# Loads of a transformer layer in one queue in order of need, with the second norm split and the fillers of attention re-placed

## What was changed

Six things are changed. (1) x tiles, both reloads of the table and the first loads of `wo`, `pk` and the bias rows are issued by GpSimd, at places given in the plan (`LB`, `LE`, `XL`, `LW`); SyncE keeps the spreading of the table, the sums and the rest. (2) The table row is held four times side by side, so that the spreading writes pieces of 3,072 bytes where they were 768; it is issued as soon as the row is there, and no longer behind the fourth group of M1. (3) `wst` has four buffers instead of two, loaded by items `WL`; all `wo` chunks are folded before the unpacking. (4) The second norm is two items, `H2` (scale, shift) and `AM` (largest value, scales), placed by distances in `BEHIND`. (5) K of the first three stages goes out by ScalarE, and so do all row sums. (6) The MG groups are spaced evenly over the first stage and into the second, and the end of each feed-forward falls later, partly into the next stage.

```diff
+BEHIND = {1: (("Z2", 3), ("H2", 8), ("AM", 10), ("QZ", 13), ("B", 16), ("T2", 18)),
+          2: (("Z2", 3), ("H2", 6), ("AM", 8), ("QZ", 10), ("B", 12), ("T2", 13)),
+          3: (("Z2", 2), ("H2", 3), ("AM", 4), ("QZ", 5), ("B", 6), ("T2", 7))}
 def _feed_forward(qc, between):
...
+    groups = two("O", t0) + two("O", t1) + b[0]
+    if qc < 2:
+        groups += two("O", t2) + two("F", t0) + b[1] + two("O", t3) + two("F", t1) + two("F", t2) + b[2] + two("F", t3)
+    else:
+        groups += two("F", t0) + b[1] + two("O", t2) + two("F", t1) + b[2] + two("O", t3) + two("F", t2) + two("F", t3)
+    parts = [("part", g, i) for g in groups for i in range(PARTS)]
...
-    seq = [k0[1], q0[1], ("L1", 4), ("L1", 5), ("Z1", 4), ("Z1", 5), k0[2], q0[2], v[1]] + _project(2)
-    seq += [k0[3], q0[3], v[3]] + _project(3) + [v[5], k0[4], q0[4], mg[0], v[7], k1[0], q1[0], k0[5], q0[5]]
-    seq += [k1[1], q1[1], mg[1], k1[2], q1[2], k0[6], q0[6], v[8], v[9], k1[3], q1[3], mg[2], k0[7], q0[7], v[10]]
-    seq += [k1[4], q1[4], v[11], mg[3], v[12], k1[5], q1[5], v[13], k1[6], q1[6], v[14], mg[4], k1[7], q1[7], v[15]]
+    seq = [k0[1], ("L1", 4), q0[1], ("L1", 5), k0[2], *_norms(2), q0[2], ("XL", 8), ("XL", 9), v[1], *_columns(2),
+           ("L1", 6), k0[3], ("L1", 7), q0[3], *_norms(3), mg[0], v[3], v[5], *_columns(3), k0[4], q0[4],
+           v[7], k1[0], mg[1], q1[0], k0[5], ("L1", 8), q0[5], ("L1", 9), k1[1], q1[1], *_norms(4), mg[2], k0[6],
+           q0[6], ("XL", 10), k0[7], q0[7], ("XL", 11), *_columns(4), k1[2], mg[3], q1[2], ("L1", 10), k1[3], v[8],
+           ("L1", 11), q1[3], v[9], *_norms(5), ("LW",), k1[4], mg[4], q1[4], v[10], ("XL", 12), v[11], k1[5],
+           q1[5], *_columns(5), ("XL", 13), v[12], k1[6], mg[5], q1[6], v[13], v[14], k1[7], q1[7], v[15],
+           ("WL", 2), ("WL", 3)]
...
-    seq = _project(4) + [("PK", 4), v[16], v[17], ("PK", 5), mg[5], wof[0], v[18], wof[1], v[19], ("PK", 6)]
+    wof = [x for c in range(NCH) for x in (("WOF", c), ("WL", c + 4))]
+    seq = [v[16], *wof[0:2], v[17], mg[6], *wof[2:4], v[18], *wof[4:6], v[19], *wof[6:8], v[20], *wof[8:10],
+           v[21], *wof[10:12], v[22], *wof[12:14], mg[7], *wof[14:16], ("BO",), v[23], ("PK", 4), k2[0], ("PK", 5),
...
-        wst = place("wst", [128, 2, D], F32, at_wf)
+        wst = place("wst", [128, 4, D], F32, at_wf)
...
-            e.tensor_copy(staub[:], stau[:]).then_inc(v_set, 1)
+            e.tensor_copy(staub[:], stau[:].unsqueeze(1).to_broadcast([16, 4, 384])).then_inc(v_set, 1)
...
+            def out_keys(qc, d):
+                e.wait_ge(t_k, NTH[("K", qc, d)])
...
+                e.activation(sK[:, qc, d, :], out_of(("K", qc, d)), AF.Identity, bias=sbkc[:, d:d + 1],
+                             scale=F1).then_inc(a_k, 1)
...
         def gpsimd(e):
...
             for j in range(8):
                 e.dma_start(out=wma[j][:].rearrange("p c j -> p (c j)"), in_=wma_d[j]).then_inc(l_wma[j], 16)
+                for t in {0: (0, 1), 2: (2, 3)}.get(j, ()):
+                    load_x(t)
...
+            def load_table(i, heads):
+
+                e.wait_ge(l_tau[i], 16)
+                e.dma_start(out=sE[:, heads, :], in_=AP(dtau, 128 * 384 * heads.start + 127, [
+                    [383, 128], [128 * 384, heads.stop - heads.start], [1, 240]])).then_inc(l_E[i], 16)
+
+            def first_loads():
+                load_block(0)
+                load_block(1)
+                e.dma_start(out=wv[:, 0, :, :].rearrange("p c j -> p (c j)"), in_=wv_d[0]).then_inc(l_wv0, 16)
+                load_table(0, slice(0, 4))
+                load_block(2)
+                load_block(3)
+                load_x(4)
+                load_x(5)
+                e.dma_start(out=wv[:, 1, :, :].rearrange("p c j -> p (c j)"), in_=wv_d[1]).then_inc(l_wv1, 16)
+                load_block(4)
+                load_block(5)
+                load_x(6)
+                load_x(7)
+                load_block(6)
+                load_block(7)
...
+                elif item[0] == "LB":
+                    first_loads()
+                elif item[0] == "LE":
+                    load_table(1, slice(4, NH))
+                elif item[0] == "XL":
+                    t = item[1]
+                    e.wait_ge(a_z1, t - 1 if t >= 10 else t - 7)
+                    load_x(t)
+                elif item[0] == "LW":
+                    e.wait_ge(t_m1, 8)
+                    for c in (0, 1):
+                        e.dma_start(out=wst[:, c, :], in_=wo_d[128 * c:128 * (c + 1), :]).then_inc(l_wst[c], 16)
+                    e.dma_start(out=pk[:], in_=pk_d[:]).then_inc(l_pk, 16)
...
         def sync(e):
...
-            for t in range(4):
-                load_x(t)
+            def spread_table(i, heads):
+
+                n = heads.stop - heads.start
+                e.dma_start(out=dtau[heads].rearrange("h (r c) j -> h r (c j)", c=4),
+                            in_=staub[heads].rearrange("h c j -> h (c j)").unsqueeze(1).to_broadcast([n, 32, 1536])
+                            ).then_inc(l_tau[i], 16)
+
             e.dma_start(out=eye[:], in_=eye_d[:]).then_inc(l_eye, 16)
             e.wait_ge(v_set, 9)
-            e.wait_ge(t_m1, 4)
...
             spread_table(0, slice(0, 4))
+            spread_table(1, slice(4, NH))
             e.wait_ge(t_m1, 6)
-            load_x(4)
-            load_x(5)
-            load_table(0, slice(0, 4))
-            load_x(6)
-            load_x(7)
-            spread_table(1, slice(4, NH))
-            load_table(1, slice(4, NH))
```

More of the change, by code:

```diff
@@ L42 @@
 NEAR_NO = {s: i for i, s in enumerate(NEAR)}
+PARTS = 4
 PSUM_KINDS = ("T1", "K", "Q", "V", "O", "T2", "F", "MG", "WB", "SD")
@@ L48, in _blk, with two @@
     return BLOCK_NO[which, max(qc, 1), d]
+BEHIND = {1: (("Z2", 3), ("H2", 8), ("AM", 10), ("QZ", 13), ("B", 16), ("T2", 18)),
+          2: (("Z2", 3), ("H2", 6), ("AM", 8), ("QZ", 10), ("B", 12), ("T2", 13)),
+          3: (("Z2", 2), ("H2", 3), ("AM", 4), ("QZ", 5), ("B", 6), ("T2", 7))}
 def _feed_forward(qc, between):
-    t = 4 * qc
+    t0, t1, t2, t3 = range(4 * qc, 4 * qc + 4)
+    def two(kind, t):
+        return [(kind, t, 0), (kind, t, 1)]
     b = [list(x) for x in between]
[L55 to L61, removed]
+    groups = two("O", t0) + two("O", t1) + b[0]
[4 more added lines that the diff above has]
+    parts = [("part", g, i) for g in groups for i in range(PARTS)]
+    at = {}
+    for t in (t0, t1, t2, t3):
+        end = parts.index(("part", ("O", t, 1), PARTS - 1))
+        for kind, lag in BEHIND[qc + 1]:
+            at.setdefault(end + lag, []).append((kind, t))
+    return [x for n, part in enumerate(parts) for x in [part] + at.get(n, [])]
@@ L73, in _last_feed_forward, with _columns, _norms @@
             ("F", t + 2, 0), ("F", t + 2, 1), ("B", t + 3), ("T2", t + 3), ("F", t + 3, 0), ("F", t + 3, 1)]
[L76 to L83, removed]
+def _columns(pr):
+    return [("T1", pr, 0), ("T1", pr, 1)]
+def _norms(pr):
+    return [("Z1", 2 * pr), ("Z1", 2 * pr + 1)]
 COST = {"T1": 0.6, "T2": 0.6}
-PARTS = 4
@@ L95, in _parts @@
             out.append((item, COST[item[0]]))
+        elif item[0] == "part":
+            out.append((item, 0.435))
         elif item[0] in PSUM_KINDS:
@@ L144, in _make_plan @@
+    rest = _feed_forward(0, [k2[4:6], k2[6:8], q2[6:8]])
+    cut = rest.index(("part", ("O", 3, 1), PARTS - 1)) + 1
+    seq += rest[:cut] + q2[:6]
     fill |= _spread(seq, 1, 1.5)
-    seq = _project(6) + v[24:26] + _project(7) + v[26:32] + k3[:1]
-    seq += _feed_forward(1, [[], [k3[1]], [k3[2]], [k3[3]], [q3[0]], [q3[1]], [q3[2]]])
+    seq = rest[cut:-2 * PARTS] + _columns(6) + [("L1", 14), ("L1", 15)] + rest[-2 * PARTS:]
+    seq += [v[24], *_norms(7), *v[25:27], *_columns(7), *v[27:32], k3[0]]
@@ L192, in _make_order @@
             put_out(("T1", 1, 1))
-    late = []
     later = {}
@@ L205, in _make_order @@
         order += [("EX", s + 1), ("EM", s + 1)]
-        order += late + later.pop(s, []) + later.pop(s + 1, []) + blocks + loads
-        late.clear()
+        order += later.pop(s, []) + later.pop(s + 1, []) + blocks + loads
         blocks.clear()
@@ L452, in build_nc @@
         l_rb = [sem(f"l_rb{i}") for i in range(2)]
-        l_wst = [sem(f"l_wst{i}") for i in range(2)]
+        l_wst = [sem(f"l_wst{i}") for i in range(8)]
         t_tau, t_m1, t_ht, t_k, t_q, t_v = (sem(n) for n in ("t_tau", "t_m1", "t_ht", "t_k", "t_q", "t_v"))
@@ L460, in build_nc @@
             sem(n) for n in ("v_set", "a_sil", "a_tau", "v_m1", "v_ht", "v_k", "v_q", "a_v"))
+        a_k = sem("a_k")
         v_bn1, v_st1, g_r1, a_z1, a_ht = (sem(n) for n in ("v_bn1", "v_st1", "g_r1", "a_z1", "a_ht"))
-        a_p, v_p, o_sum, v_num, v_rec, v_nrm = (sem(n) for n in ("a_p", "v_p", "o_sum", "v_num", "v_rec", "v_nrm"))
+        a_p, v_p, a_sum, v_num, v_rec, v_nrm = (sem(n) for n in ("a_p", "v_p", "a_sum", "v_num", "v_rec", "v_nrm"))
         v_mg, v_gat, v_wo, v_un, v_wf, v_bo, v_ca, v_cb, v_one = (
```

(78 more changed lines are left out.)

56 lines of the change are left out of this document (19 added, 37 removed).

## The program it belongs to

```
mod = silu(c) @ wmod -> sa, ca, ga, sb, cb, gb          # 6 x 1024 per batch element
ga, gb = sign * max(|.|, 0.25)
h = layernorm(x) * (1 + ca) + sa
q, k, v = h @ Wq.T + bq, ...                            # 16 heads of 64
attn = softmax(q k^T + rel_emb[bucket(i - j)] / 8 + causal)
x = x + ga * ((attn v) @ Wo.T + bo)
h = layernorm(x) * (1 + cb) + sb
xq = round(h * 127 / max|h|) * max|h| / 127             # per row
x = x + gb * (xq @ ternary(packed).T * weight_scale + bias)
```

## Where the time went without the edit

| | before |
|---|---|
| median of 3 runs | 781.08 us (779.54 to 789.04) |
| profiled execution | 783.44 us, span of the slowest core 781.8 us |
| spans of the cores | 768.5 to 781.8 us, granted clock 0.921 to 0.935 |
| PE busy | 619.2 us (79%) |
| DVE busy | 389.2 us (50%) |
| ACT busy | 386.4 us (49%) |
| POOL busy | 90.5 us (12%) |
| DMA moved | 78.46 MB, mean 100 GB/s |

### Profiler output for the unedited kernel

How to read it: one execution, slowest core, us unless ns; L and a number is a source line. 1 busy time by engine, 2 the same in 40 slices (tenths; PEclk the granted TensorE clock), 3 DMA queues, 4 the chain that set the end, 5 groups by cost and what they waited for, 6 DMA issues and landing times.

```text
span 781.8 us, 11791 instructions; the slowest of 8 cores (768.5 to 781.8 us)
## 1 busy us (share of the span) xinstructions
PE 619.2 (79%) x3073; PEld 270.0 (35%) x3073; DVE 389.2 (50%) x768; ACT 386.4 (49%) x460; POOL 90.5 (12%) x192
## 2 busy tenths in 40 slices
PE   2984588188977787859989997998999878997865
PEld 2951243033433332324434332333333332332322
DVE  2220475034467476765652266555334664343585
ACT  1211273022337533443669775776777766775042
POOL 4400131001121200200110011000000000000020
PEclk9998699679999978899999998999999998997998
DMA  7999739714476954124640101233320001201102
GB/s 234 323 172 246 143 96 240 201 39 116 121 167 167 279 97 102 22 50 112 127 106 8 21 8 35 89 70 81 95 48 9 8 1 62 88 8 61 55 27 82
DMA packets 39581, 78.46 MB, mean 100 GB/s; under 512 B 14527, under 2 KB 20575, under 8 KB 38112
## 3 DMA queue, kind: packets, MB, share of 16 engines
q0 software_dynamic: 13056, 39.87, 23.3%
q1 hardware_dynamic: 26464, 37.84, 16.8%
HBM read 82.22 MB, written 10.02 MB: 118 GB/s over the span
## 4 chain that ended last, share of the span: by engine, by line
PE 50%; DMA 18%; ACT 11%; DVE 10%; issue 10%; DVEq 1%; POOL 0%; ACTq 0%; SPq 0%; POOLq 0%
PE p_o L648 12%; PE p_f L566 11%; PE p_s L627 7%; ACT sP L1100 7%; DMA dtau<-staub 5%; PE p_f L712 5%; PE p_f L580 5%; PE p_f L666 4%; DMA sden<-rows 3%; DMA wst<-wo 3%; DMA wma<-wma 3%; DMA sE<-dtau 2%; ACT rows L1109 2%; DVE sam L988 2%; DMA x<-x 1%
## 5 line engine op out<-in xcount | busy, mean ns | idle before, releaser
L1100 ACT ACTIVATE sP<-p_s 128x1024 bf16<-128x1024 f32 (+1 forms) x320 | 271.3, 895 | 234.6 <-PE p_s L627 233.1
L648 PE MATMUL p_o<-sP,sV 128*65 128x512 bf16 (+3 forms) x640 | 154.5, 365 | 21.1 <-DVE sP L923 14.8
L923 DVE TENSOR_TENSOR sP<-sP,sE 128x480 bf16<-128x480 bf16 (+2 forms) x152 | 51.4, 360 | 149.2 <-ACT sP L1100 120.4
L566 PE MATMUL p_f<-hT,wqk_s 128*128 128x512 bf16 x368 | 99.1, 406 | 19.1 <-DVE sK L819 7.8
L627 PE MATMUL p_s<-sQ,sK 64*128 64x512 bf16 (+3 forms) x640 | 96.0, 362 | 11.2 <-ACT sP L1100 9.8
L648 PEld LDWEIGHTS p_o<-sP,sV 128*65 128x65 bf16 x640 | 59.1, 113 | 104.6 <-issue 80.2
L580 PE MATMUL p_f<-wv_s,hT 128*128 128x512 bf16 x240 | 63.2, 408 | 17.7 <-ACT hT L1129 11.6
L566 PE MATMUL p_f<-hT,wo_s 128*128 128x512 bf16 x128 | 33.3, 410 | 40.1 <-DVE clm L846 19.6
L712 PE MATMUL p_f<-wf_s,qT 128*128 128x512 bf16 x208 | 55.8, 395 | 5.1 <-DVE qT L1013 3.1
L566 PEld LDWEIGHTS p_f<-hT,wqk_s 128*128 128x128 bf16 x368 | 36.5, 103 | 65.6 <-issue 32.4
L627 PEld LDWEIGHTS p_s<-sQ,sK 64*128 64x128 bf16 x640 | 23.7, 94 | 89.9 <-issue 87.7
(11 more groups left out here) (128 smaller groups left out, 624.3 us busy)
## 6 DMA issues: line engine op xcount, KB each, us to landing
wmb<-wmb POOLq DMA_DIRECT2D x32, 512.0 KB, 8.7
wqk_s<-wqk POOLq DMA_DIRECT2D x40, 256.0 KB, 5.0
wma<-wma POOLq DMA_DIRECT2D x8, 1024.0 KB, 23.5
x<-x SPq DMA_DIRECT2D x15, 512.0 KB, 5.1
out<-x SPq DMA_DIRECT2D x15, 512.0 KB, 2.7
sx<-x SPq DMA_DIRECT2D x11, 512.0 KB, 8.3
wst<-wo SPq DMA_DIRECT2D x8, 512.0 KB, 10.3
srb<-drec SPq DMA_DIRECT2D x31, 128.0 KB
```

Of the source, the lines that this page charges most:

```text
L566: m = e.matmul(pb, wblk[BLOCK_AT[n]][:, 128 * c:128 * (c + 1)], hT(qc)[:, c, :], start=(c == 0), stop=(c == NCH - 1))
L648: m = e.matmul(p_o[0:65, 512 * hb + qoff:512 * (hb + 1)], sV[:, kt, 2 * d + hb, :], sP[:, s % 4, hb, qoff:512], start=(kt == 0), stop=(kt ...
L923: e.tensor_mul(sP[:, s % 4, :, lo:lo + width], sP[:, s % 4, :, lo:lo + width], sE[:, 2 * d:2 * d + 2, skip:skip + width]).then_inc(v_p, 1)
L1100: e.activation(sP[:, s % 4, :, qoff:512], p_s[s % 2][:].rearrange("p (h j) -> p h j", h=2)[:, :, qoff:512], AF.Exp, bias=EXPB, scale=F1).t ...
```

## Forecast, written ahead of the run

TensorE works 619 of 782 us; the change was to act mainly on its waits for transfers in the first 300 us. Gains of 24, 17, 10 and 4 us make 55, less 4: 51 us, or 730 us, range 706 to 754.

## Measured

New time over old: 0.959, so faster.

The changed kernel takes 750.22 us (median of 4 runs, 746.81 to 754.84), the kernel before beside it 781.07 us; the ratio is 0.959, with a 95% interval of 0.9562 to 0.9618. It is 31 us faster, where 51 were forecast. Of the executions of each kernel some ran slow, with one die at a lower granted clock, as the 754.84 us here: the medians count them, the ratios and intervals leave them out.

What follows compares the result with a forecast made beforehand.

Steps and rivals of the forecast that it cites:

- the side: Whole kernel: faster by over 2%, chance 0.92; within 2% had 0.05 and slower by over 2% had 0.03.
- First step: Attention's start at 85 us: spreading the position table earlier in larger pieces, its reload between the weights, gains 24 us.
- Second step: Row sums' transfer at 131 us, behind the second table in SyncE's queue: falls to a few microseconds, gaining 17 us.
- Third step: Output weights, two transfers of 12 us: four buffers and an earlier issue hide most, gaining 10 us.
- Fourth step: Short waits: split norm and moved feed-forward gain 4 us; keys and last sums cost ScalarE about 24 us, mostly with room.
- Fifth step: Loads up to 229 us: about 40 MB must come in about 180 us, some 220 GB/s; 4 us taken off.
- the fear that GpSimd's single order turns freed waits into new ones: GpSimd's in-order queue: late weights and modulation rows replace freed waits, about 776 us; within 2% had chance 0.05.
- the largest term: The position table's earlier spreading and reload at attention's start, 24 us.
- the term for the feed-forward: Short waits shortened by the moved feed-forward, counted together with the split norm as 4 us.

## Review

### Why the prediction was right on the side and short on the size

Attention runs here as 320 steps in four stages, which begin at steps 0, 32, 96 and 192; the times of steps are medians of the eight cores.

**The main cause of the gain.** Two parts carry most of it where each was tried by itself. Moving the end of the first feed-forward from the second stage of attention into the third is worth about 14 us: with this alone undone the changed kernel took 763.74 us, 0.9774 of the kernel before, where the whole change has 0.959. And loading 2 MB of output and packed weights later, out of a burst of transfers at 115 to 150 us, is worth about 12 us: that alone in the kernel before took 771.32 us, 0.9848 of it. The two are measured from opposite ends and can't be added to 26 of the 31 us: with the early place of the 2 MB put back into the changed kernel it took 749.36 us, no slower beyond the intervals (0.9542 to 0.9678 against 0.9562 to 0.9618). There steps 12 to 24 took 10 us longer, and of these 8 came back in steps 24 to 32 and 80 to 96; in the traces the median core ended 5 us later. Other loads are spaced in the changed kernel as well; whether the spacing of the modulation rows, which was not tried alone, does the same service there stays open.

By stages, the first gains 14 us at its end, and the second 31, of which 23 are the feed-forward's move. The third loses 17, 3 of them by this move, and the fourth gains 13; the two together take 326.4 us where they took 322.5. The fourth stage takes about 162 us in all traces of the changed kernel and its variants, and 173 to 175 in those of the kernel before and its own, so none of the parts tried one by one is what shortens it; what does stays open. The second norm in two items, the row sums on ScalarE and the rest of the new order of the fillers were not tried alone.

**First step: 24 us from the table.** The position table's early and larger transfers were to give 24 us. They gave 8 at the second pair of steps (81.6 us for 89.9) with the whole change, and the table part alone took 781.2 us, 0.9963 with an interval up to 1.0008. This is the step that failed most. Its reading was too large to begin with: it took VectorE's wait of 28.6 us as all the table's and had all else there by 56 us. But the first exponential that the table multiplies began at 63.6 us, and TensorE stood 18.9 us, until 86.7. The kernel before, core 4 (start us, us, what):

```profile
63.57 1.73 ACT L1100 ACTIVATE sP<-p_s 128x1024 bf16<-128x1024 f32 x2 [0.63 <-PE p_s L627]
84.81 0.73 DVE L923 TENSOR_TENSOR sP<-sP,sE 128x480 bf16<-128x480 bf16 x2 [28.55 <-DMA sE<-dtau]
86.67 3.57 PE L566 MATMUL p_f<-hT,wo_s 128*128 128x512 bf16 x8 [18.87 <-DVE sK L819]
```

And it took the wait as a matter of order: bring the table forward. But while VectorE waited the transfer engines were full. The kernel before, core 4 (length, busy us of the engines, clock, DMA share, GB/s):

```profile
20.00:40.00 20.00, 18.48 (x103) 18.37 (x103) 4.49 (x12) 4.96 (x4) 10.37 (x24) 1.00 1.05 315
40.00:60.00 20.00, 17.49 (x75) 11.30 (x73) 4.47 (x12) 3.13 (x6) 0.29 (x1) 1.00 1.04 172
60.00:80.00 20.00, 6.59 (x31) 2.55 (x29) 0.00 (x0) 2.92 (x4) 0.00 (x0) 0.78 1.05 242
```

At a share of 1.04 to 1.05 nothing was free for a transfer that comes earlier: with the table part alone its reload, ready 30 us earlier, took 35 us where it had taken 13. In the changed kernel the share is 1.00 to 1.04 in the same stretches, and the modulation columns ended 8.5 us later. Their delay has two causes in GpSimd's one order, x tiles ahead of the fourth column load and a wait for the table ahead of two norms: with both taken away the columns ended at 46.9 us, as before the change. Yet the second pair of steps still began at 82.4 us, because the projections then waited for their weights. Five arrangements of the same loads put that point between 78.9 and 86.1 us, where the forecast needed 66, and the one with 78.9 had put off 1.1 MB of the table and paid for it at step 8 (109.6 us for 105.8). Order moved the start by a few microseconds, and these bytes put off by 2.7; no run put off more.

**Second step: 17 us from the row sums, which were said to stand behind the second table.** The size was near (steps 12 to 16 went from 32.7 to 18.2 us, 14 us), the reason was wrong: in the kernel before the second table had landed at 104 us, and the sums were issued at 130.9. How the wait for their 4 KB reaches TensorE is in the waits of core 4 from 125 to 165 us (us in total, times, longest): VectorE stands for the sums, and TensorE for what VectorE does next.

```profile
DVE sinv L936 <- DMA sden<-rows: 17.2, 1, 17.2
PE p_f L566 <- DVE clm L846: 18.0, 1, 18.0
```

With the table alone out of the way the sums' transfer still took 25.3 us. With the 2 MB of weights moved to the other queue it took 18.6 us. With the same 2 MB in the same queue as before but later it took 8.2 us, and the stretch 16.1 us. So this transfer waits for the bytes that stand before the transfer engines, whichever engine issued them. The Trainium skill, page DMA: Bandwidth & Descriptors, section Issuing engines are not separate DMA queues, says that transfers started by different engines run on the same 16 transfer engines and interleave, so that another issuing engine saves only issue time; the runs agree, with 29.6 us for the stretch on the other queue and 16.1 us at the other time.

**Third step: 10 us from four buffers for the output weights.** Steps 32 to 48 shrank from 43.3 to 28.1 us. With the feed-forward's end put back they took 36.8 us, so some 6 us of the 15 are left for the buffers and the order of the folding. They were not tried alone.

**Fourth step: 4 us from the split norm and the moved feed-forward, and none from the keys moved to ScalarE.** The feed-forward alone was about 14, the keys nothing that can be measured (750.64 us with them back on VectorE); the split norm was not tried alone. Of all terms this was the one most under-sized. The same 72 matmuls made the second stage 23 us longer and the third 3: they were 18 us of busy time there and 10 here, and in the third stage TensorE was idle for 24 of 162 us without them, at a granted clock of 0.96, and for 19 of 165 with them, at 0.98 (core 4). The second stage had idle time too, 28 of 164 us with the work in it, so idle time alone does not say why the third takes the work so cheaply; this stays open in part. I had counted only short waits, and the move between stages as nothing.

**Fifth step: 4 us off for bytes that must come sooner.** The idea was right and far too small: the start gave 16 us less than counted, and steps 24 to 32 gave 8.6 us back (28.1 to 36.7 us), of which 4.7 hang on the new place of the 2 MB (32.0 us with the old one). Of the fear that GpSimd's single order turns freed waits into new ones this much came true, but not the whole gain.

**The clock.** TensorE's busy time fell from 619.2 to 603.3 us with the same instructions, as the granted clock of the dies rose from 0.932 and 0.926 to 0.967 and 0.964. In the hole at 130 to 160 us it had been 0.71, and TensorE pays for such a wait a second time right behind it: eight matmuls of the same shape took 1.89 us before the wait and 3.57 right behind it (kernel before, core 4). The granted clock was 1.00 from 125 to 132 us and 0.56 from 157 to 164, close to the lower of its two levels (1.2 of 2.4 GHz). The forecast had no term for that.

```profile
129.39 1.89 PE L566 MATMUL p_f<-hT,wqk_s 128*128 128x512 bf16 x8
157.86 3.57 PE L566 MATMUL p_f<-hT,wo_s 128*128 128x512 bf16 x8 [18.02 <-DVE clm L846]
```

**How much was luck.** The side was right for a sound reason: transfers did hold TensorE up. That 750 us still lies within 706 to 754 is in part luck: the largest term failed, the second came near its size for a wrong reason, the term for the feed-forward was 10 us too small, and the clock helped without having been counted.

### What to carry to other kernels

Before a wait for a transfer is counted as a gain, look at the share of the transfer engines while it lasts, and at when the waiting engine's other inputs came. In this kernel, where the share was full, a transfer could not be had earlier without another being later; moving 2 MB out of such a stretch helped, and moving them to another queue did not. And the same work can lengthen one stage by 23 us and another by 3: what a move is worth is read from how much longer each stage gets, not from the busy time that is moved.

### What the runs showed of the hardware that was not expected

A 4 KB transfer took 24.4 us behind 2 MB of its own queue, 18.6 us with the same 2 MB in another queue, and 8.2 us when they came later; 1.9 us is what it took at 166 us in the kernel before, in a stretch with a share of 0.41. And larger pieces did not make the table's spreading quick where the engines were full: 384 KB in pieces of 3,072 bytes, issued at 9.6 us, had GpSimd waiting for them until 31 us, with the columns' loads in flight. The pieces of 768 bytes had taken 41.2 us, at a later time; what of the difference is due to the size of the pieces no run shows.
